# ScalarE's place for an edge network's jobs in the last two layers of a graph network

### What is the reference?

```python
# layer 2
norm = deg_inv_sqrt[row] * deg_inv_sqrt[col]
agg = segment_sum(norm[:, None] * x[col], row)
x = layernorm(x + relu(agg @ W.T + b))
# layer 3
gate = silu(edge_attr @ W1.T + b1) @ W2.T + b2      # 40 -> 48 -> 48
gate = gate + adapt_logit
cw = where(distances < 6.0, 0.5 * (cos(pi * distances / 6.0) + 1.0), 0.0)
msg = gate * h[dst] * (cw * mj)[:, None]
agg = segment_sum(msg, src) / clip(segment_sum(mj, src), 1e-8)[:, None]
```

### What does the change do?

Three things change. ScalarE's jobs of group g - 1 now stand amid its chunk steps of group g, as many after each `begin(c)` as there are jobs per chunk. TensorE's and SyncE's order stays. In the first part of layer 3 (`not reading`) the gates of a group are scaled by two VectorE operations over all 25 tiles, behind the one-hots, in place of 25 ScalarE activations; from group 40 on ScalarE scales as before.

```diff
--- before.py
+++ after.py
@@ -1638,7 +1638,7 @@
             dist = s.sb("dist", [P, 2, GT])
             under = s.sb("under", [P, 2, GT])
             cut = s.sb("cut", [P, 2, GT])
-            self_cut, cut_made, self_coef = s.sem("self_cut"), s.sem("cut_made"), s.sem("self_coef")
+            self_cut, cut_made, self_coef, self_gate = s.sem("self_cut"), s.sem("cut_made"), s.sem("self_coef"), s.sem("self_gate")
         block = s.block()
 
         @block.sync
@@ -1792,6 +1792,13 @@
                         v.tensor_tensor(oht[:, chunk_edges(c)], bc(nid[:, c:c + 1], [WK, CE]), dstb[:, ds((g % 2) * GE + c * CE, CE)], ALU.is_equal).then_inc(oht_ready, 1)
                     dve.wait_ge(oht_ready, m + NCH)
                     v.tensor_scalar(nid[:, :], nid[:, :], float(WN), None, ALU.add).then_inc(self_nid, 1)
+                if gated and not reading:
+                    dve.wait_ge(edge_in, (g + 1) * EDGE)
+                    dve.wait_ge(coef_ready, g + 1)
+                    v.tensor_tensor(gate[:, :, 0:F], gin[:, ds(g % 2, 1), :, :].rearrange("p o t f -> p (o t) f"),
+                                    bc(cwg[:, :].rearrange("p (t o) -> p t o", o=1), [P, GT, F]), ALU.mult).then_inc(self_gate, 1)
+                    dve.wait_ge(self_gate, g + 1)
+                    v.tensor_tensor(gate[:, :, 0:F], gate[:, :, 0:F], bc(cwa[:, :].rearrange("p (t o) -> p t o", o=1), [P, GT, F]), ALU.add).then_inc(gate_ready, NCH)
 
                 def take(c):
                     dve.wait_ge(look_ready, last * NCH + NCH + c + 1)
@@ -1958,9 +1965,10 @@
                 act.nop(nofuse=True)
                 act.dma_start(d["gates"][:, ds(job(g, many, j) * GT + c * CT, CT), :].rearrange("p t f -> p (t f)"), made[:, h, :]).then_inc(made_out[h], 16)
 
-            def jobs(g, many):
-                silu(g, many, 0)
-                for i in range(many * NCH):
+            def some_jobs(g, many, c):
+                if many and c == 0:
+                    silu(g, many, 0)
+                for i in range(c * many, (c + 1) * many):
                     if i + 1 < many * NCH:
                         silu(g, many, i + 1)
                     copy_made(g, many, i)
@@ -1968,7 +1976,7 @@
             if gated:
                 cut_weights(0)
 
-            def group(g, head, many):
+            def group(g, head, reading, end, many):
                 _starts, _rounds, _before, last = load_group(act, "act", pl, r, g)
 
                 def make_gates(c):
@@ -1991,32 +1999,32 @@
                     act.wait_ge(look_taken, g * NCH + c + 1)
                     nc.scalar.activation(look[c], bc(zero[:, :].rearrange("p (t f) -> p t f", f=1), [P, CT, LW]), ACT.Copy).then_inc(look_zero, 1)
 
-                if gated:
+                if gated and reading:
                     act.wait_ge(edge_in, (g + 1) * EDGE)
                     act.wait_ge(coef_ready, g + 1)
                     for c in range(NCH):
                         make_gates(c)
                 begin(0)
+                some_jobs(g - 1, many, 0)
                 for c in range(1, NCH):
                     begin(c)
                     clear_look(c - 1)
+                    some_jobs(g - 1, many, c)
                 clear_look(NCH - 1)
-                if gated and many >= 0:
+                if gated and not end:
                     cut_weights(g + 1)
-                if many > 0:
-                    jobs(g, many)
 
             with act.Fori(0, 1) as g:
-                group(g, True, 2)
+                group(g, True, False, False, 0)
             for k in range(4):
                 nc.scalar.activation(agg[:, k * (WIDE // 2):(k + 1) * (WIDE // 2)], bc(zero[:, 0:1], [P, WIDE // 2]), ACT.Copy).then_inc(agg_zero, 1)
             for begin, end, many in spans:
-                with act.Fori(max(begin, 1), end) as g:
-                    group(g, False, many)
-            with act.Fori(JOBS, NG - 1) as g:
-                group(g, False, 0)
+                with act.Fori(begin + 1, end + 1) as g:
+                    group(g, False, False, False, many)
+            with act.Fori(READ0, NG - 1) as g:
+                group(g, False, True, False, 0)
             with act.Fori(NG - 1, NG) as g:
-                group(g, False, -1)
+                group(g, False, True, True, 0)
             act.wait_ge(w_in, 8 * 16)
             for h in range(2):
                 act.wait_ge(made_out[h], stores(h) * 16 + 16)
```

### What does the profiler show before the change?

One profiled execution on the slowest core, in us unless ns is written; L12 is line 12 of the kernel. 1 busy time (PEld: TensorE's weight loads), 2 busy tenths in 40 slices (PEclk: granted clock), 3 DMA queues, 4 the chain that ended last, 5 costly groups with the idle time before them and its releaser, 6 DMA issues. The chain is left out here.

```text
span 25731.9 us, 304731 instructions
## 1 busy us (share of the span) xinstructions
PE 11378.4 (44%) x63600; PEld 9565.1 (37%) x63601; DVE 9724.8 (38%) x26262; ACT 4115.7 (16%) x11323; POOL 11039.2 (43%) x11411
## 2 busy tenths in 40 slices
PE   5555555555545555544443333334532233333334
PEld 5555555555333333332232333333421123333334
DVE  3444444444555444530111444434511123333335
ACT  1000000001111111122221001011132222222221
POOL 3444444444333333333334444444334444444443
PEclk9999999999655555555555555555555555555555
DMA  4222223222111111122222112212221211122121
GB/s 97 65 65 65 65 65 66 66 65 61 31 30 32 32 32 32 32 51 62 63 64 59 55 53 55 55 54 55 53 61 55 58 55 55 56 56 56 55 55 48
DMA packets 1610939, 1406.88 MB, mean 55 GB/s; under 512 B 1018792, under 2 KB 1477691, under 8 KB 1606446
## 3 DMA queue, kind: packets, MB, share of 16 engines
q1 hardware_dynamic: 633320, 636.64, 9.5%
q0 software_dynamic: 410000, 462.80, 7.7%
q10 hardware_dynamic: 567508, 306.27, 4.4%
HBM read 984.46 MB, written 420.15 MB: 55 GB/s over the span
## 5 line engine op out<-in xcount | busy, mean ns | idle before, releaser
L1727 POOL DMA_INDIRECT order<-l_msg,l_uring x6250 | 6045.7, 967 | 7813.8 <-ACT l_uring L1988 6003.1
L1863 PE MATMUL ps<-l_ordb,l_ohs 128*128 128x49 f32 x15040 | 3317.4, 414 | 4950.6 <-DVE acc L1770 3103.4
L1863 PEld LDWEIGHTS ps<-l_ordb,l_ohs 128*128 128x128 f32 x15040 | 3246.6, 332 | 5021.2 <-DVE acc L1770 3146.5
L545 POOL DMA_INDIRECT l_rows<-btab,l_sd x3125 | 2977.4, 953 | 3303.2 <-DMA l_sd<-in_sd 2091.6
L1079 POOL DMA_INDIRECT l_rows<-y,l_sd x1875 | 1810.5, 966 | 2997.4 <-DMA l_sd<-in_sd 2464.1
L1770 DVE TENSOR_TENSOR acc<-acc,ps 128x49 f32 x7520 | 1526.9, 206 | 3880.7 <-DMA btab<-pro_stb 2135.7
L701 PE MATMUL ps<-l_ohe,l_hid 128*128 128x32 f32 x6250 | 1370.3, 365 | 2549.0 <-issue 2548.4
L701 PEld LDWEIGHTS ps<-l_ohe,l_hid 128*128 128x128 f32 x6250 | 1436.8, 323 | 2498.9 <-issue 2498.3
L1293 PE MATMUL ps<-l_okey,l_hlo 128*128 128x294 bf16 x2520 | 758.6, 422 | 2078.7 <-DVE l_okey L1190 733.9
L1870 PE MATMUL ps<-l_eat,l_w 80*96 80x384 f32 x1250 | 981.1, 889 | 1511.9 <-DMA l_rows<-y,l_sd 1302.0
L686 PE MATMUL ps<-l_rhs,l_lhs 64*128 x6250 | 1422.0, 424 | 283.3 <-DVE l_rows L622 119.6
(11 more groups left out here) (312 smaller groups left out, 14799.5 us busy)
## 6 DMA issues: line engine op xcount, KB each, us to landing
l_ordb<-order SPq DMA_DIRECT2D x752, 250.0 KB
l_dstb<-ids SPq DMA_DIRECT2D x250, 600.0 KB
order<-l_msg,l_uring POOLq DMA_INDIRECT x6250
order<-l_zero ACTq DMA_DIRECT2D x125, 775.0 KB
l_eat<-in_ea40P SPq DMA_DIRECT2D x625, 120.0 KB, 2.1
gates<-l_made ACTq DMA_DIRECT2D x625, 120.0 KB, 1.7
l_gin<-gates SPq DMA_DIRECT2D x125, 600.0 KB
l_rows<-btab,l_sd POOLq DMA_INDIRECT x3125
```

The source lines that it names most:

```text
L545: pool.indirect_dma_start(rows[:, t, :], None, d["btab"], bass.IndirectOffsetOnAxis(ap=sd[:, t, 0:1], axis=0)).then_inc(gat[c], 16)
L1727: pool.indirect_dma_start(d["order"], bass.IndirectOffsetOnAxis(ap=uring[:, t:t + 1], axis=0), msg[:, t, :], None).then_inc(sc[c], 16)
L1863: done = t.matmul(red[b % 2][:, k * MW:(k + 1) * MW], ohs[b][:, k, :], ordb[b][:, k, 0:MW], start=True, stop=True)
```

### How fast was the old version?

| what | value |
|---|---|
| median of 3 runs | 25739.73 us (25738.33 to 25744.6) |
| the profiled execution, its span | 25733.71 us, 25731.9 us |
| PE busy | 11378.4 us (44%) |
| DVE busy | 9724.8 us (38%) |
| ACT busy | 4115.7 us (16%) |
| POOL busy | 11039.2 us (43%) |
| layer 2 stands at about | 11340 to 18400 us |
| layer 3 stands at about | 18600 to 25500 us |

### Did it help?

| | median us | runs |
|---|---|---|
| before | 25737.97 | 8 (25717.68 to 25752.23) |
| changed | 24846.15 | 8 (24803.15 to 24864.53) |

A forecast was written before the change was run, and what follows sets the result against it. The prediction took a chain through every group, not a busy engine, to bound the first parts of the last two layers. 25740 - 430 (layer 2) - 310 (layer 3) = 25000 us, range 24550 to 25480.

The forecast's parts named there:

- Layer 2's term: In layer 2's first part, scatters started earlier, beside the jobs, save about 11 us in each of 39 groups, 430 us.
- Layer 3's term: In layer 3's first part, 8 two-job groups gain 12 us and 31 one-job groups 7 us, 310 us, VectorE's scaling included.
- The way to the slower side: Jobs and scatters wait on each other per chunk: a group 5 us or more above 66.7, near 26000 us; slower 0.08.

### Why was the prediction right in its total and wrong in both its terms?

The forecast was 25000 us, 740 us below the kernel before, and 892 us were measured: the right direction and the right path. It summed two terms, 430 us from layer 2 and 310 us from layer 3. Measured in the profiled executions they were 813 and 96 us. The errors, 383 us too little and 214 us too much, went opposite ways, and that the total came nearer than either term is luck.

**The main cause: layer 2's scatters now run beside the jobs, and no longer beside the next group's loads and look-up and ahead of its jobs.** The kernel with VectorE's scaling alone took 25498.5 us, and with layer 2's jobs moved as well 24698.07 us on the same chip: the new place in layer 2 alone gives 800 us, nearly all of the 892. A group of its first part went from 67.0 to 46 us, 39 times.

**Layer 2's term was mis-sized, 11 us a group forecast and 21 measured.** The forecast let TensorE's wait of 19.36 us ahead of the jobs shrink by 10 to 15 us. In the cycles read it went from 19.4 to 0.6 us. The forecast also left out that the next group's loads and look-up stood beside the scatters: from the request of the ids to the last look-up it took 21.6 us and now takes 11.1 us. It did allow for slower jobs, and they are: from the first hidden matmul to the next ids 26.3 us before, 34.4 us after. Hence 18.8 + 10.5 - 8.1 = 21.2 us; over 34 groups the medians give 21.2 + 8.2 - 8.2. That the scatters were behind the first two was shown by the kernel before with a fifth of its scatters: its wait is 0.61 us, from ids to jobs 16.7 us in place of 41, and a group takes 43 in place of 67 us. What TensorE waited for was no other engine: the recorded semaphore updates show the increment of its own last look-up matmul 18.8 us after that matmul's modelled end, and 0.01 us after it with a fifth of the scatters or with the change.

**Layer 3's term was too large, 310 us forecast and 96 measured; the step that failed is that the gain of the place and the gain of the scaling add.** The forecast gave 12 us to each of 8 groups with two jobs and 7 us to each of 31 with one, in all 96 and 217 us. Measured from starts of the coefficients, the first 8 groups gave 36 us and the next 31 gave 37 us, about 1 us each, so most of the miss lies in the groups with one job. VectorE's scaling alone gave 226 and 242 us on two chips. The jobs' place without it gave as much as the whole change (24850.83 us against 24846.15 us, 0.9663 and 0.9653 of the times before). Given the scaling, the new place in layer 3 cost 141 us on one chip: with it 24839.51 us, with layer 3's jobs put back 24698.07 us, and groups with one job 55.7 against 49.0 us. On another chip the kernel with layer 3's jobs put back took 0.9666 of the time before, and the whole change, which has no run there, 0.9651 and 0.9653 elsewhere: on that chip this cost isn't shown.

The reason is that in layer 3 another wait became the last one. Against the kernel with layer 3's jobs put back, TensorE's wait ahead of the jobs fell from 14.1 to 0.6 us (medians of the groups with one job). But SyncE asks for the next ids, windows and gates only behind the last hidden matmul, now amid the scatters: the ids 10.6 us after the last features in place of 2.1, the windows 9.8 us after the ids in place of 1.0. With it the look-up ended 28.8 us after the ids in place of 20.2, and from the first hidden matmul to the next ids it was 26.6 us in place of 15.0. The next coefficients wait for the gates. With those loads asked for ahead of the features the kernel took 24437.29 us and a group of layer 3 47.1 us: this load chain set the group. ScalarE's copies, which wait up to 12 us, were the rival; with five buffers in place of two the group kept 54.3 us.

**VectorE's scaling was priced right** (1.48 us forecast for each operation, 1.41 measured). But beside the new place it only brings the first scatter 1 us nearer to the coefficients, since it stands behind 3.75 us of one-hots.

**The way to the slower side did not come.** It had each job wait for the scatters of its chunk, and put a group at 5 us or more above 66.7. In layer 2 the jobs took 8 us longer, and the group fell to 46 us.

**What stays open** is by what means scatters hold the other engines. The traces show two forms of it. The increments of TensorE's matmuls are recorded late: by 18.8 us in the wait above, and by 10.5 us (median) for 71 of 146 copies of ScalarE in layer 3 after the change. The profile models the ends of matmuls, so whether the matmul or only its increment was late can't be told. And SyncE was not held by a semaphore between the ids and the windows: the one that it asks for there (19301.51) had been set at 19269.44, and its register and semaphore instructions there each started about 1.4 us after the one before. The same semaphore instruction in the changed kernel amid scatters, and ahead of them with layer 3's jobs put back:

```profile
L1665 SPq EVENT_SEMAPHORE  x1: 699/699/699, 19301.5 to 19301.5; - x1
...
L1665 SPq EVENT_SEMAPHORE  x1: 17/17/17, 19032.9 to 19032.9; - x1
```

The Trainium skill, Runtime: NRT & Kernel Launch, section "Instruction fetch mechanics", says that a taken branch out of the loaded pages forces a fetch by DMA before the engine goes on, and such fetches could be slow beside scatters. The traces speak against it here: the instruction queue q14 moved no packet from 12563 to 12604 us before the change and none from 19264 to 19320 us after it, and TensorE's wait ended before its branch (12603.43 and 12603.67).

### What carries over to other kernels?

Read a cycle's length from starts of an instruction that stands once in it, and split it at the points where one engine hands over to the next; then each term can be sized apart, and a change that moves work beside other work must be charged on both sides. Before two gains are added, ask whether they shorten the same wait: here one part used up the other's gain and then lost some, because the loads moved into the busy stretch. When work is moved earlier, move the requests of the next loads as well.

### What did the runs show of the hardware?

Indirect scatters slow more than their own queue. GpSimd issued one every 1.27 us (0.97 busy and 0.30 idle), yet 20 more of them in a group lengthened the other engines' cycle by 24 us in the kernel before, where the DMA engines' mean busy share was 0.22. The increment of TensorE's last look-up matmul was recorded 21.6 us (median of 36 groups) after the modelled end of the matmul, and 0.01 us after it with a fifth of the scatters. In layer 3, SyncE's issues of ids and windows lay 1 us apart ahead of the scatters and 9.8 us apart amid them, with no semaphore to wait for: the instructions between took 0.7 to 1.4 us, where they had taken 0.02 to 0.19 us.
